# A transformer block on one core: scores with the keys stationary, and 32x32 turns on VectorE in place of TensorE transposes of the probabilities

### What is the reference?

```python
def block(x, pos_ids, time_emb, ...):          # x: 32 x 32 x 256
    h = ada_rms(x, time_emb, ln1_w, ln1_tw)
    q = (h @ Wq.T) -> [b, 8, s, 32];  k = (h @ Wk.T), v = (h @ Wv.T) -> [b, 1, s, 32]
    q, k = apply_rope(q, pos_ids), apply_rope(k, pos_ids)
    scores = einsum('bkgsd,bktd->bkgst', q, k) / sqrt(32)
    attn = softmax(scores, axis=-1)
    ctx = einsum('bkgst,bktd->bkgsd', attn, v)
    x = x + ctx @ Wo.T
    h = ada_rms(x, time_emb, ln2_w, ln2_tw)
    return x + (silu(h @ Wg.T) * (h @ Wu.T)) @ Wd.T   # Wg, Wu: 1024 x 256, Wd: 256 x 1024
```

### What does the change do?

For groups 1 to 3 the operands of the score matmuls change places. The block-diagonal keys of a tile are stationary and 256 columns of `qkT` move, so that a group has two score matmuls instead of four, and the scores come out with key positions on the partitions. VectorE turns each 32x32 block (`turn_scores`, from PSUM to the new tile `score`), after which the maximum, the subtraction and the exponential work as before, but from SBUF. A second turn of 32x32 blocks (`turn_prob`) writes `probT`. The TensorE transposes and ScalarE's copy of `probT` are gone for these groups. Group 0 stays as it was.

```diff
--- before.py
+++ after.py
@@ -119,6 +119,7 @@
         kbd = sb("kbd", [P, CT, BPT, SEQ])
         vbd = sb("vbd", [P, CT, VB + BPT])
         top = sb("top", [P, CT * HG * BPT])
+        score = sb("score", [P, CT * HG * P])
         below = sb("below", [P, CT * HG * P])
         prob = sb("prob", [P, CT * HG * P])
         probT = sb("probT", [P, CT * HG * P])
@@ -170,7 +171,8 @@
         rotb_ready, rot_ready = sem("rotb_ready"), sem("rot_ready")
         q0_copied, rotb1_ready = sem("q0_copied"), sem("rotb1_ready")
         qk_ready, qkT_ready, kbd_ready, vbd_ready = sem("qk_ready"), sem("qkT_ready"), sem("kbd_ready"), sem("vbd_ready")
-        scores_ready, top_ready, below_ready = sem("scores_ready"), sem("top_ready"), sem("below_ready")
+        scores_ready, turned_ready = sem("scores_ready"), sem("turned_ready")
+        top_ready, below_ready = sem("top_ready"), sem("below_ready")
         prob_ready, probT_ps, probT_ready = sem("prob_ready"), sem("probT_ps"), sem("probT_ready")
         ctx_ready, inv_ready, ctxn_ready, ctxT_ready = sem("ctx_ready"), sem("inv_ready"), sem("ctxn_ready"), sem("ctxT_ready")
         proj_ready, x2_ready = sem("proj_ready"), sem("x2_ready")
@@ -333,6 +335,13 @@
                     pe.wait_ge(x2_ready, CT * g)
                     pe.wait_ge(h2_lo, CT * g)
                 pe.wait_ge(kbd_ready, done(g, c0, n))
+                if g:
+
+                    for c in range(CT):
+                        mm = pe.matmul(ps_s[:, span(c, 1, HG * P)], kbd[:, c].rearrange("p b t -> p (b t)"),
+                                       qkT[:, c, 0:HEADS * HD], start=True, stop=True)
+                    mm.then_inc(scores_ready, n)
+                    return
                 for c in range(c0, c0 + n):
                     for j in range(HG):
                         mm = pe.matmul(bank_s(g, c0, n)[:, span((c - c0) * HG + j, 1, P)], qkT[:, c, span(j, 1, P)],
@@ -341,12 +350,7 @@
 
             def turn_probs(g, c, n):
                 pe.wait_ge(prob_ready, done(g, c, n))
-                if g:
-                    pe.wait_ge(h2_lo, CT * g)
-                else:
-                    pe.wait_ge(in_pb, 16)
-                if g == 1:
-                    pe.wait_ge(vbd_ready, CT * (g + 1))
+                pe.wait_ge(in_pb, 16)
                 for i in range(n * HG):
                     mm = pe.transpose(bank_t(g, c, n)[:, span(i, 1, P)], prob[:, span(c * HG + i, 1, P)], ident)
                 mm.then_inc(probT_ps, n)
@@ -453,7 +457,6 @@
                 scores(a, 0, CT)
                 for m in range(2, 5):
                     gate_up(g, m)
-                turn_probs(a, 0, CT)
                 gate_up(g, 5)
                 context(a, 0, CT)
                 gate_up(g, 6)
@@ -635,9 +638,27 @@
             def by_row(ap):
                 return ap.rearrange("p (n t) -> p n t", t=SEQ)
 
+            def rows_of(g, c, n):
+                return by_row(score[:, :] if g else bank_s(g, c, n))
+
+            def turn_scores(g):
+
+                dve.wait_ge(scores_ready, CT * (g + 1))
+                dve.wait_ge(below_ready, CT * g)
+                dve.transpose(score[:, :], ps_s[:, :]).then_inc(turned_ready, CT)
+
+            def turn_prob(g):
+
+                dve.wait_ge(prob_ready, CT * (g + 1))
+                dve.wait_ge(ctx_ready, CT * g)
+                dve.transpose(probT[:, :], prob[:, :]).then_inc(probT_ready, CT)
+
             def take_max(g, c, n):
-                dve.wait_ge(scores_ready, done(g, c, n))
-                dve.tensor_reduce(top[:, span(c, n, HG * BPT)], by_row(bank_s(g, c, n)), AX.X, ALU.max).then_inc(top_ready, n)
+                if g:
+                    dve.wait_ge(turned_ready, CT * g)
+                else:
+                    dve.wait_ge(scores_ready, done(g, c, n))
+                dve.tensor_reduce(top[:, span(c, n, HG * BPT)], rows_of(g, c, n), AX.X, ALU.max).then_inc(top_ready, n)
 
             def take_below(g, c, n):
                 rows = n * HG * BPT
@@ -645,7 +666,7 @@
                 dve.wait_ge(top_ready, done(g, c, n))
                 if g:
                     dve.wait_ge(prob_ready, CT * g)
-                dve.tensor_tensor(by_row(below[:, span(c, n, HG * P)]), by_row(bank_s(g, c, n)),
+                dve.tensor_tensor(by_row(below[:, span(c, n, HG * P)]), rows_of(g, c, n),
                                   t.unsqueeze(2).broadcast_to([P, rows, SEQ]), ALU.subtract).then_inc(below_ready, n)
 
             def invert(g, c, n):
@@ -771,6 +792,7 @@
                     hidden(g, 0)
                 gated(g, 1)
                 hidden(g, 1)
+                turn_scores(a)
                 take_max(a, 0, CT)
                 take_below(a, 0, CT)
                 gated(g, 2)
@@ -780,6 +802,7 @@
                         finish(g - 1, c)
                 gated(g, 3)
                 hidden(g, 3)
+                turn_prob(a)
                 gated(g, 4)
                 hidden(g, 4)
                 gated(g, 5)
@@ -894,7 +917,7 @@
             def exps(g, c, n):
                 act.wait_ge(below_ready, done(g, c, n))
                 if g:
-                    act.wait_ge(probT_ps, CT * g)
+                    act.wait_ge(probT_ready, CT * g)
                 sl = span(c, n, HG * P)
                 act.activation(prob[:, sl], below[:, sl], ACT.Exp, scale=float(HD) ** -0.5).then_inc(prob_ready, n)
 
@@ -980,7 +1003,6 @@
                 if b < GROUPS:
                     squares_1(b)
                 tanh(g, 4)
-                copy_probT(a, 0, CT)
                 high_hidden(g, 3)
                 tanh(g, 5)
                 high_hidden(g, 4)
```

### Where does the old version spend its time?

One profiled execution on the slowest core, in us unless ns is written; L12 is line 12 of the kernel. 1 busy time (PEld: TensorE's weight loads), 2 busy tenths in 40 slices (PEclk: granted clock), 3 DMA queues, 4 the chain that ended last, 5 costly groups with the idle time before them and its releaser, 6 DMA issues. The chain is left out here.

```text
span 110.0 us, 2405 instructions
## 1 busy us (share of the span) xinstructions
PE 104.8 (95%) x782; PEld 97.5 (89%) x782; DVE 71.5 (65%) x171; ACT 55.2 (50%) x148; POOL 51.0 (46%) x71
## 2 busy tenths in 40 slices
PE   5997999999999998999999999999999999999990
PEld 4885867679999978999999999999999899999990
DVE  0289679985946996598859935987664354666311
ACT  3166879987884265215862472255524622444400
POOL 1028587699999645205258342052432310554500
PEclk9999999999999999999999999999999999999999
DMA  3969999500000000000010000001100000200011
GB/s 66 273 194 341 421 419 419 223 6 0 0 3 0 6 0 0 0 0 6 31 64 3 0 6 0 3 0 54 48 0 0 3 0 6 95 0 0 0 51 50
DMA packets 3420, 7.68 MB, mean 70 GB/s; under 512 B 592, under 2 KB 1616, under 8 KB 3408
## 3 DMA queue, kind: packets, MB, share of 16 engines
q1 hardware_dynamic: 3120, 7.25, 17.9%
q10 hardware_dynamic: 288, 0.27, 1.1%
HBM read 6.47 MB, written 1.05 MB: 68 GB/s over the span
## 5 line engine op out<-in xcount | busy, mean ns | idle before, releaser
L1033 POOL TENSOR_TENSOR hf_l<-hf,hf_h 128x256 fp32r<-128x256 f32 x32 | 25.3, 794 | 41.2 <-ACT hf_h L919 41.2
L402 PE MATMUL ps_gu<-h_h,wgu_h 128*128 128x256 f32 x128 | 27.1, 292 | 0.0
L402 PE MATMUL ps_gu<-h_h,wgu_l 128*128 128x256 f32 x128 | 25.7, 282 | 0.0
L402 PE MATMUL ps_gu<-h_l,wgu_h 128*128 128x256 f32 x128 | 25.6, 282 | 0.0
L912 ACT ACTIVATE th<-ps_gu 128x256 f32<-128x256 f32 x32 | 12.2, 381 | 24.3 <-PE ps_gu L402 24.2
L700 DVE SCALAR_TENSOR_TENSOR sg<-th,ps_gu 128x256 f32<-128x256 f32 x32 | 13.4, 417 | 14.7 <-ACT th L912 14.2
L402 PEld LDWEIGHTS ps_gu<-h_h,wgu_h 128*128 128x128 f32 x128 | 19.9, 189 | 0.5 <-ACT h_h L892 0.4
L402 PEld LDWEIGHTS ps_gu<-h_l,wgu_h 128*128 128x128 f32 x128 | 19.8, 189 | 0.0
L402 PEld LDWEIGHTS ps_gu<-h_h,wgu_l 128*128 128x128 f32 x128 | 19.7, 188 | 0.0
L919 ACT ACTIVATE hf_h<-hf 128x256 fp32r<-128x256 f32 x32 | 13.1, 411 | 8.9 <-DVE hf L709 8.9
L709 DVE TENSOR_TENSOR hf<-sg,ps_gu 128x256 f32<-128x256 f32 x32 | 13.4, 419 | 0.9
(11 more groups left out here) (145 smaller groups left out, 188.5 us busy)
## 6 DMA issues: line engine op xcount, KB each, us to landing
wgu<-in_w_gu SPq DMA_DIRECT2D x4, 512.0 KB, 9.5
xk<-in_x_tok SPq DMA_DIRECT2D x2, 512.0 KB, 9.6
wd<-in_w_d SPq DMA_DIRECT2D x2, 512.0 KB, 11.1
out_x<-xk SPq DMA_DIRECT2D x3, 256.0 KB, 2.2
pb<-in_pack_b SPq DMA_DIRECT2D x1, 576.0 KB, 7.2
xt<-in_xT SPq DMA_DIRECT2D x1, 512.0 KB, 8.0
wqkv<-in_w_qkv SPq DMA_DIRECT2D x1, 320.0 KB, 4.8
pa<-in_pack_a SPq DMA_DIRECT2D x1, 288.0 KB, 2.9
```

Of the source, the lines that this page charges most:

```text
L402: mm = pe.matmul(ps_gu[:, n % RING, part, :], w[:, m, span(part * KH + k, 1, P)], h[:, k, :], start=(step == 0 and k == 0), stop=(step == ...
L1033: pool.tensor_tensor(hf_l[:, m], hf[:, m], hf_h[:, m].bitcast(F32), ALU.subtract).then_inc(hf_lo, 1)
```

### How long did it take before?

| | before |
|---|---|
| median of 3 runs | 112.05 us (111.87 to 112.17) |
| the profiled execution, its own time | 111.8 us |
| its span in the trace | 110.0 us |
| PE (matmul) busy | 104.8 us, 95% |
| DVE (VectorE) busy | 71.5 us, 65% |
| ACT (ScalarE) busy | 55.2 us, 50% |
| POOL (GpSimd) busy | 51.0 us, 46% |
| granted TensorE clock | 1.00 |

### What did the forecast say?

TensorE was taken to bound the stage. The sum was 1.3 us of transposes minus 0.1 for the scores minus 0.1 to 0.2 for stalls, about 1.05 us less: 111.0 us, range 110.6 to 111.6 us.

### Faster or slower?

The kernel needs nearly the same time, 0.35% more.

| | before | after |
|---|---|---|
| median of 15 runs each | 112.08 us (111.62 to 112.31) | 112.38 us (112.02 to 113.0) |
| ratio after / before, 95% interval | | 1.0035 (1.0018 to 1.0051) |
| profiled execution, own time / span | 111.8 / 110.0 us | 112.85 / 111.1 us |

The change makes the kernel slower by about 0.3 us, where 1.05 us less had been forecast. All medians and ratios here are over fast runs; one run of the kernel with group 1 on the old path, 112.71 us, was a slow one and is left out. The ratios are not the quotients of the medians.

A forecast was written before the change was run, and what follows sets the result against it.

The forecast's parts named there:

- TensorE bounds: Stage where the change acts: TensorE sets the time; its waits are a handful, the longest in a loop 0.3 us.
- a block off its queue comes off the time: TensorE's queue: removing a block shortens the time by that block, as long as nothing that feeds TensorE becomes late.
- The size of what goes: TensorE's four probability transposes per group: 0.35 us plus 0.08 on the next pair, some 0.43 us, three times 1.3 us.
- The 0.1 us that the sum set aside for the scores: Score matmuls, eight records exchanged for four: even, with up to 0.06 us per group allowed for unequal tails; 0.1 in the sum.
- the second turn, of the probabilities, would land just when TensorE wants it: VectorE's second transpose ends near 56.0, context product wants to start at 56.02: stall of 0 to 0.15 us per group.
- the forecast's 0.1 to 0.2: TensorE's stalls at the context products: 0.1 to 0.2 us subtracted in the sum from the 1.3 us gained.
- the first turn pushes the queue by 0.7 us: VectorE's first added transpose, 0.71 us, delays everything behind it by 0.7 us; hidden product ends near 55.3 instead of 54.57.
- the first loop is like the second: Times read around one group, 54.51 to 56.37, were taken for each group: 0.43 us per group, three times 1.3 us.
- The strongest way to the other side: Second transpose late in all three groups, context product waits 0.6 us or more: 112.6 us; slower by over 0.3% had 0.06.

### Why was the prediction wrong?

It forecast 111.0 us with a chance of 0.87 for faster; the kernel went from 112.08 to 112.38 us. A loop below is the stretch from one group's score matmuls to the next group's, and the chunks of gate and up products in it are counted from 0.

**The cause, outright.** Putting the turned scores into SBUF gave VectorE's subtraction of the row maxima two SBUF operands. In the first loop it starts 0.5 us after GpSimd has begun a subtraction of 2.40 us on the down weights, also with two SBUF operands, and it is held until that one ends: 2.42 us instead of 0.69. The `hidden` product of chunk 2 behind it, which frees the PSUM buffer that chunk 5 needs, ends at 33.35 us, and TensorE, which wanted to start chunk 5 at about 32.3, starts at 33.50; the page shows 1.02 us of it as a wait. The first loop becomes 1.02 us longer than before the change (23.61 us instead of 22.59). That the two numbers are equal is chance. Against the same TensorE program with the scores in PSUM, whose first loop is 22.12 us, it is 1.49 us longer: 1.2 us at the start of chunk 5, and most of the rest at the context product, whose turned probabilities come late too. Two experiments take this away from either side: with the same VectorE instructions but the scores in PSUM, the subtraction took 0.69 us beside the same GpSimd instruction and the kernel 111.27 us; with the scores left in SBUF but GpSimd's instruction cut into four, it took 0.76 us and the kernel 111.29 us, against 112.0 us before the change on the same chip. Against the 112.38 us of the changed kernel, taking the hold away gives back 1.1 us in the medians.

The Trainium skill, page "SBUF — State Buffer", section "Who interferes with whom", states that a VectorE instruction with two SBUF inputs contends with a GpSimd instruction that reads SBUF, and that one with at most one SBUF input does not, outside VectorE's two-port modes. The same page of the Trainium skill, section "Summary: rules for kernel authors", states that the second one to issue "**fully blocks** until the first finishes". By that rule the three cases here come out as measured: 2.42 us with two SBUF operands, 0.69 us with one in PSUM, and 0.76 us where the piece that was running had only about 0.2 us left (an estimate from its start at 28.99, its length of 0.73 and VectorE's start at 29.52). The trace agrees.

**That TensorE bounds, and that a block off its queue comes off the time: right.** In the second loop the distance between score blocks fell from 21.84 to 21.47 us. With group 1 left on the old path the second loop fell by 0.39 us, the rest behind the third scores by 0.41 us, and the kernel took 111.43 us (ratio 0.9931).

**The size of what goes, 0.43 us of transposes per group, with the scores even: right.** The transposes and what they cost the next pair are gone, and the new score block with the pair behind it is 1.10 us, the old one 1.13. The 0.1 us that the sum set aside for the scores was not needed.

**That the second turn, of the probabilities, would land just when TensorE wants it, for a stall of 0 to 0.15 us per group: right.** In the second loop the turned probabilities come at 57.29 us, and TensorE starts the context product at 57.37 as it would have, but needs 0.10 us more for it (the block and the pair behind it 1.23 instead of 1.13 us). Where they came 0.39 us ahead of it, in the first loop with the scores in PSUM, it needed no more than before (1.14 us). Over the three groups of that kernel this adds up to about 0.2 us, the forecast's 0.1 to 0.2.

**That the first turn pushes the queue by 0.7 us and that the first loop is like the second: this step failed.** The forecast read VectorE's timing in the second loop alone and multiplied by three. In the second loop that was right: the `hidden` product of chunk 2 ended 3.82 us behind the start of the score block before the change and 4.47 us after it, 0.65 us later. In the first loop it was 3.83 and 6.21 us, so the push was 2.38 us instead of 0.7; with the scores in PSUM it was 0.67 us. The forecast added new instructions and left the lengths of the others as they were, though the change moved an operand of two of them from PSUM to SBUF. The maximum, which reads one operand, kept its 0.69 us even beside GpSimd; the subtraction, which reads two, did not. The trace of the kernel before already showed the effect, at 39.89 us, the other way round: GpSimd's `hf_l` took 1.73 us instead of 0.74 while VectorE's `wd_l`, with two SBUF operands, ran from 39.81 to 41.03.

From the timeline of POOL before:

```profile
39.89 1.73 POOL L1033 TENSOR_TENSOR hf_l<-hf,hf_h 128x256 fp32r<-128x256 f32 x1 [1.90 <-ACT hf_h L919]
...
44.12 0.73 POOL L1033 TENSOR_TENSOR hf_l<-hf,hf_h 128x256 fp32r<-128x256 f32 x1 [1.33 <-ACT hf_h L919]
```

**The strongest way to the other side** was named as the second turn landing late in all groups, for 112.6 us. The loss came from one instruction in one loop, ahead of the second turn, so it named the wrong instruction, and that its time lies near the measured 112.38 is luck.

**What the repaired kernels give.** With the scores in PSUM the profiled span is 109.2 us against 110.0. Its parts are +0.11 at the start, -0.47 and -0.35 in two loops and -0.09 from the third scores on. The last is made of -0.36 up to the projection and +0.27 behind it. That +0.27 goes with a late start of ScalarE, told in the last section; without it the span would be 1.07 us shorter than before, close to the 1.05 us of the forecast. The medians differ by 0.7 us.

### What carries over to other kernels?

When a change moves an operand between PSUM and SBUF, go through every instruction that reads it and ask what runs on GpSimd at that time, in each loop on its own: a two-operand VectorE instruction here went from 0.69 to 2.42 us without a wait of VectorE showing anywhere; only the engines behind it waited. Look for it in the minimum, median and maximum of one instruction, not in its mean and not among its own engine's waits. The two remedies that worked are an operand in PSUM, or shorter instructions on GpSimd. With the first, VectorE's later instructions kept their lengths; with the second, a later pair went from 1.33 to 1.87 us and the first loop gained nothing over the kernel before.

### What did the runs show of the hardware that was not expected?

The held instruction does not pay its full length after the release. VectorE's subtraction ended 0.54 us after GpSimd's, and alone it takes 0.69; in the kernel before, GpSimd's `hf_l` ended 0.59 us after VectorE's `wd_l`, and alone it takes 0.74. Both save about 0.15 us.

In the last loop ScalarE starts its copy `h_h` late in three kernels: after the change, with the scores in PSUM and with GpSimd's pieces its idle time before it is 1.57, 1.57 and 1.58 us, and in the kernel before and with group 1 on the old path it is 1.29 and 1.30 us. The kernel before and the one after, timeline of ACT:

```profile
89.03 0.60 ACT L892 ACTIVATE h_h<-ps_t 128x512 fp32r<-128x512 f32 x1 [1.29 <-issue]
```

```profile
90.02 0.60 ACT L915 ACTIVATE h_h<-ps_t 128x512 fp32r<-128x512 f32 x1 [1.57 <-issue]
```

VectorE's product that it needs ended at 88.95 us before and at 89.66 us after, so the copy followed it by 0.08 us and by 0.36 us. The low half of the same tile (`h_l`, on VectorE) waits for this copy, and TensorE for the low half, and the first chunk of the last group has a gap of about 0.26 us in it (after the change pairs start at 91.07, 91.47 and 91.81 instead of every 0.24 us). The three late kernels have the same ScalarE program, and the two others have one or three more copies in it. The releaser is given as "issue", so the profile names no engine that it waited for. What holds it was not tried and stays open.
